# Dividing the state by the gate of its row, and loading the adjacency's transpose, in a graph diffusion kernel

## The edit

The state is kept divided by its row's gate, so the matrix on its right side is N = adj plus the diagonal 1/gate terms, without the gate. M, transposed, is N transposed times the gate per row. N of rows 1 to 3 is the loaded adjacency with its diagonal block added; its transpose is made the same way from a transposed copy that the host lays out and that is loaded too (adj is 1 MB; rows 1 to 3 now come twice, 768 KB more). Row 0 alone is transposed by TensorE. The diagonals of rows 1 and 2 are added by GpSimd, those of rows 0 and 3 by VectorE. The bias rows, G and rstd are divided by the gate, and the last state is multiplied by it. GpSimd makes the terms of C with odd k and more than one power of R, in pairs of a scaling and an addition, and adds them in at the end; VectorE keeps the even ones. The order of the queues of ScalarE, VectorE and TensorE changes. The core of the diff:

```diff
-            sp.dma_start(adj_sb[:, 0:T, :], adj_column0).then_inc(shell_in[0], 16)
-            sp.dma_start(adj_sb[:, T:2 * T - 1, :], adj_row0).then_inc(row_in, 16)
-            sp.dma_start(mats[:], matrices).then_inc(mats_in, 16)
-            for s in range(1, T):
-                lo, hi = shell_start[s], shell_start[s] + len(shells[s])
-                sp.dma_start(adj_sb[:, lo:hi, :], adj_shells[s]).then_inc(shell_in[s], 16)
+            sp.dma_start(N0_sb[:, 0:T], adj_column0).then_inc(column_in, 16)
+            sp.dma_start(N0_sb[:, T:], adj_row0).then_inc(row_in, 16)
+            sp.dma_start(fc_sb, fc_w).then_inc(fc_in, 16)
+            for k in range(1, T - 1):
+                sp.dma_start(NT_sb[:, k - 1], adjT_rows[k]).then_inc(adjT_in[k], 16)
+                sp.dma_start(N_sb[:, k - 1], adj_rows[k]).then_inc(adj_in[k], 16)
             for b in range(NB):
                 sp.dma_start(xs[:, b], x_rows[b]).then_inc(x_in[b], 16)
             sp.dma_start(b_rows[:], fc_b.partition_broadcast(P)).then_inc(b_in, 16)
+            sp.dma_start(NT_sb[:, T - 2], adjT_rows[T - 1]).then_inc(adjT_in[T - 1], 16)
+            sp.dma_start(N_sb[:, T - 2], adj_rows[T - 1]).then_inc(adj_in[T - 1], 16)
+            sp.dma_start(fcT, fc_wT).then_inc(fcT_in, 16)
...
+            pool.wait_ge(diag_set, 1)
+            for k in (1, 2):
+                nc.gpsimd.tensor_tensor(diag_blocks[:, k - 1, :], ident[:], diag[:, k:k + 1].to_broadcast([P, P]),
+                                        ALU.mult).then_inc(diag_blocks_set, 1)
+            for k in (1, 2):
+                own = slice(k * P, (k + 1) * P)
+                pool.wait_ge(diag_blocks_set, k)
+                pool.wait_ge(adjT_in[k], 16)
+                nc.gpsimd.tensor_tensor(NT_sb[:, k - 1, own], NT_sb[:, k - 1, own], diag_blocks[:, k - 1, :],
+                                        ALU.add).then_inc(NT_ready[k], 1)
+                pool.wait_ge(adj_in[k], 16)
+                nc.gpsimd.tensor_tensor(N_sb[:, k - 1, own], N_sb[:, k - 1, own], diag_blocks[:, k - 1, :],
+                                        ALU.add).then_inc(N_ready[k], 1)
+
+
+            odd_steps = [0]
+
+            def odd_first(k):
+                nc.gpsimd.tensor_scalar(odd[:, ODD.index(k), :], R[:, 1, :], DT * comb(k + 1, k), 1.0, ALU.mult,
+                                        ALU.mult).then_inc(odd_chain, 1)
+                odd_steps[0] += 1
+
+            def odd_more(k, j):
+                tile = odd_term[:, j % 2, :]
+                pool.wait_ge(odd_chain, odd_steps[0])
+                nc.gpsimd.tensor_scalar(tile, R[:, j, :], DT * comb(k + j, k), 1.0, ALU.mult, ALU.mult).then_inc(odd_chain, 1)
+                pool.wait_ge(odd_chain, odd_steps[0] + 1)
+                nc.gpsimd.tensor_tensor(odd[:, ODD.index(k), :], odd[:, ODD.index(k), :], tile, ALU.add).then_inc(odd_chain, 1)
+                odd_steps[0] += 2
+
+            pool.wait_ge(R_set, 3)
+            for k in ODD:
+                odd_first(k)
+            odd_more(5, 2)
...
+            pool.wait_ge(b_in, 16)
+            for t in range(T):
+                nc.gpsimd.tensor_tensor(b_ungated[:, t, :], b_rows[:], ungate[:, t:t + 1].to_broadcast([P, P]),
+                                        ALU.mult).then_inc(b_ungated_set, 1)
+
+            pool.wait_ge(R_set, 4)
+            for k, most in ((3, 4), (1, 6)):
+                for j in range(2, most + 1):
+                    odd_more(k, j)
+            pool.wait_ge(odd_chain, odd_steps[0])
+            pool.wait_ge(C_chain, FR_READ[1])
+            nc.gpsimd.tensor_tensor(C[:, 1, 1:GIANT, :], C[:, 1, 1:GIANT, :], odd[:], ALU.add).then_inc(odd_added, 1)
...
-                nc.gpsimd.tensor_tensor(xq[:, t], q[:, t, :, GIANT - 1, :], xs[:, :, t, :], ALU.add).then_inc(xq_set, 1)
+                nc.gpsimd.tensor_scalar(gated_q[:, t], q[:, t, :, GIANT - 1, :], gate[:, t:t + 1], 1.0, ALU.mult,
+                                        ALU.mult).then_inc(gated_q_set, 1)
+                pool.wait_ge(gated_q_set, t + 1)
+                nc.gpsimd.tensor_tensor(xq[:, t], gated_q[:, t], xs[:, :, t, :], ALU.add).then_inc(xq_set, 1)
...
+            def n_high(k):
+
+                if k:
+                    act.wait_ge(N_ready[k], 1)
+                    rows = N_sb[:, k - 1]
+                else:
+                    act.wait_ge(N_ready[0], 1)
+                    act.wait_ge(row_in, 16)
+                    rows = N0_sb[:, T - 1:].rearrange("p t d -> p (t d)")
+                nc.scalar.activation(N_hi[:, k], rows, ACT.Copy, accum_out=u_col[:, k:k + 1]).then_inc(N_hi_set, 1)
+
+            def mt_high(k):
+
+                act.wait_ge(gate_set, 1)
+                act.wait_ge(NT_ready[k], 1)
+                nc.scalar.activation(MT_hi[:, k], NT_sb[:, k - 1], ACT.Copy, scale=gate[:, k:k + 1]).then_inc(MT_hi_set, 1)
...
-            l_column(0)
             act.wait_ge(R_done, 3)
             nc.scalar.activation(R[:, 3:5, :], ps_tp[1][:, 0:2 * P], ACT.Copy).then_inc(R_set, 1)
-            l_high(0)
-            l_column(1)
-            l_row(1)
-            l_high(1)
-            lt_high(1)
+            n_high(0)
             act.wait_ge(R_done, 4)
             nc.scalar.activation(R[:, 5:9, :], ps_tp[1][:], ACT.Copy).then_inc(R_set, 1)
-            l_column(2)
-            l_row(2)
-            l_high(2)
-            lt_high(2)
-            l_high(3)
+            for k in range(1, T - 1):
+                mt_high(k)
+                n_high(k)
+            mt_high(T - 1)
+            act.wait_ge(eps_set, 1)
             act.wait_ge(ln_chain, 6)
-            nc.scalar.activation(std[:], var_eps[:], ACT.Sqrt).then_inc(std_set, 1)
-            lt_high(3)
+            nc.scalar.activation(std[:], spread[:], ACT.Sqrt, scale=0.25, bias=eps[:]).then_inc(std_set, 1)
+            n_high(T - 1)
+            act.wait_ge(minus_mean_set, 1)
             for t in range(T):
                 nc.scalar.activation(centered[:, t, :], xs[:, 1, t, :], ACT.Identity,
                                      bias=minus_mean[:, T + t:T + t + 1]).then_inc(centered_set, 1)
+            l2_high(0)
             for t in range(T):
                 act.wait_ge(centered_set, t + 1)
                 if t == 0:
                     act.wait_ge(ln_chain, 11)
                 ins = nc.scalar.activation(normed[:, 1, t, :], centered[:, t, :], ACT.Copy, scale=rstd[:, T + t:T + t + 1])
             ins.then_inc(normed1_set, 1)
+            x0_high(0)
+            l2_high(1)
             b_rows_whole()
             x0T_whole(0)
+            x0T_whole(1)
+            x0_high(1)
+            l2_high(2)
+            first_s_high(0)
+            l2_high(3)
+            first_s_high(1)
             x0T_high(0)
-            x0T_whole(1)
             x0T_high(1)
-            x0_high(0)
-            x0_high(1)
-            l2_high(0)
-            l2_high(1)
-            first_s_high(0)
-            l2_high(2)
-            first_s_high(1)
-            l2_high(3)
             z_high(0)
-            act.wait_ge(C_chain, C_COMPLETE[0])
+            act.wait_ge(G_set, 16)
+            for t in range(T):
+                nc.scalar.activation(G_ungated[:, t].rearrange("p (j d) -> p j d", d=D), G[:, :, 1, :], ACT.Copy,
+                                     scale=ungate[:, t:t + 1]).then_inc(G_ungated_set, 1)
+            act.wait_ge(C_chain, C_COMPLETE)
             nc.scalar.activation(C_hi[:, 0], C[:, 0], ACT.Copy).then_inc(C_hi_set, 1)
             z_high(1)
-            act.wait_ge(C_chain, C_COMPLETE[1])
+            act.wait_ge(odd_added, 1)
...
+            def transpose_n0():
+
+                pe.wait_ge(ident_set, 1)
+                pe.wait_ge(column_in, 16)
+                for r in range(T - 1, -1, -1):
+                    if r == 0:
+                        pe.wait_ge(N_ready[0], 1)
+                    ins = nc.tensor.transpose(ps_st[0][:, r * P:(r + 1) * P], N0_sb[:, T - 1 - r, :], ident[:])
+                ins.then_inc(NT0_done, 1)
...
+                pe.wait_ge(MT_lo_set, T)
+                nc.tensor.matmul(ps_acc[m][:], N_hi[:, k, rows], MT_lo[:, k, :], start=False, stop=False)
+                pe.wait_ge(N_lo_set, T)
+                nc.tensor.matmul(ps_acc[m][:], N_lo[:, k, rows], MT_hi[:, k, :], start=False, stop=True).then_inc(L2T_done, 1)
...
-            pe.wait_ge(ident_set, 1)
-            transpose_l(0)
+            transpose_n0()
             powers_of_r(3, 4, 1, 4)
             fr(0)
-            l2_high_part(0)
-            transpose_l(1)
-            l2_low_parts(0)
-            transpose_l(2)
-            l2_high_part(1)
-            l2_low_parts(1)
-            transpose_l(3)
-            l2_high_part(2)
-            l2_low_parts(2)
-            fr(1)
+            for k in range(T - 1):
+                l2_high_part(k)
+                l2_low_parts(k)
+            l2_high_part(T - 1)
+            for m in range(T):
+                l2_last(m)
             b_power_rows()
```

(172 more changed lines are left out.)

116 lines of the change are left out of this document (34 added, 82 removed).

## What the kernel has to compute

```python
h = relu(layernorm(x))                       # x: 16 x 512 x 128
x0 = h
h = einsum('bnd,ed->bne', h, fc_w) + fc_b
w_eff = w * clip(d, 0, 1) @ w.T              # 128 x 128
for _ in range(8):                           # Euler steps, dt = 1/8
    ax = einsum('nm,bmd->bnd', adj, h)       # adj: 512 x 512
    f = sigmoid(alpha)[:, None] * 0.5 * (ax - h) + h @ w_eff - h + x0
    h = h + dt * f
out = x + h
```

## Baseline

| | before |
| --- | --- |
| time, median of 3 runs | 68.99 us (68.95 to 69.14) |
| profiled execution, its own time | 68.73 us |
| its span, slowest core | 66.9 us |
| TensorE matmuls, busy | 63.4 us (95%) |
| VectorE, busy | 49.3 us (74%) |
| ScalarE, busy | 26.9 us (40%) |
| GpSimd, busy | 9.5 us (14%) |

### Its profile

How to read it: one execution, slowest core, us unless ns; L and a number is a source line. 1 busy time by engine, 2 the same in 40 slices (tenths; PEclk the granted TensorE clock), 3 DMA queues, 4 the chain that set the end, 5 groups by cost and what they waited for, 6 DMA issues and landing times.

```text
span 66.9 us, 1145 instructions; the slowest of 8 cores (66.3 to 66.9 us)
## 1 busy us (share of the span) xinstructions
PE 63.4 (95%) x404; PEld 54.6 (82%) x404; DVE 49.3 (74%) x138; ACT 26.9 (40%) x61; POOL 9.5 (14%) x36
## 2 busy tenths in 40 slices
PE   5999999999999999999999999999999999999940
PEld 5986448778848898888999878888899999999930
DVE  0427759998999999999999908998792860890550
ACT  5771449964947993950603000221020630440000
POOL 4380000285400000000000000444040000000000
PEclk9999999999999999999999999999999999999999
DMA  0768960000000092000000000000000000000062
GB/s 0 200 102 263 287 221 25 0 10 0 5 0 2 5 242 71 0 0 0 0 10 0 0 0 0 0 0 0 0 0 0 0 10 0 0 0 0 0 211 102
DMA packets 2177, 2.96 MB, mean 44 GB/s; under 512 B 244, under 2 KB 1532, under 8 KB 2172
## 3 DMA queue, kind: packets, MB, share of 16 engines
q1 hardware_dynamic: 2172, 2.89, 15.1%
HBM read 2.36 MB, written 0.53 MB: 43 GB/s over the span
## 4 chain that ended last, share of the span: by engine, by line
PE 81%; DMA 10%; SPq 2%; DVE 1%; issue 1%
PE ps_acc L367 11%; PE ps_acc L366 11%; PE ps_acc L365 11%; DMA adj_sb<-adj_shell 10%; PE ps_tp L365 6%; PE ps_tp L367 5%; PE ps_tp L366 5%; PE ps_acc L412 4%; PE ps_acc L415 4%; PE ps_st L367 4%; PE ps_st L365 4%; PE ps_st L366 4%; PE ps_acc L407 3%; PE ps_tp L450 3%; PE ps_st L399 2%; PE ps_st L428 2%
## 5 line engine op out<-in xcount | busy, mean ns | idle before, releaser
L305 ACT ACTIVATE S_hi<-S 128x256 fp32r<-128x256 f32 x12 | 5.0, 418 | 18.9 <-DVE S L666 18.9
L365 PE MATMUL ps_acc<-S_hi,L2T_hi 128*128 128x256 f32 x32 | 8.9, 277 | 0.0
L366 PE MATMUL ps_acc<-S_lo,L2T_hi 128*128 128x256 f32 x32 | 8.9, 277 | 0.0
L367 PE MATMUL ps_acc<-S_hi,L2T_lo 128*128 128x256 f32 x32 | 8.9, 277 | 0.0
L567 DVE TENSOR_TENSOR S_lo<-S,S_hi 128x256 fp32r<-128x256 f32 (+1 forms) x14 | 6.9, 507 | 0.3 <-ACT S_hi L305 0.3
L239 POOL TENSOR_TENSOR xq<-q,xs 128x256 f32<-128x256 f32 x4 | 3.0, 738 | 28.9 <-DVE q L656 28.9
L366 PEld LDWEIGHTS ps_acc<-S_lo,L2T_hi 128*128 128x128 f32 x32 | 6.0, 188 | 0.0
L365 PEld LDWEIGHTS ps_acc<-S_hi,L2T_hi 128*128 128x128 f32 x32 | 6.0, 188 | 0.0
L367 PEld LDWEIGHTS ps_acc<-S_hi,L2T_lo 128*128 128x128 f32 x32 | 6.0, 188 | 0.0
L690 DVE SCALAR_TENSOR_TENSOR C<-R,C 128x128 f32<-128x128 f32 x25 | 5.6, 283 | 0.1
L371 PE MATMUL ps_acc<-const-bfloat16-1.0 128*128 128x128 bf16 x36 | 4.3, 299 | 0.8 <-PEq L827 0.8
(11 more groups left out here) (149 smaller groups left out, 162.9 us busy)
## 6 DMA issues: line engine op xcount, KB each, us to landing
xs<-x_rows SPq DMA_DIRECT2D x2, 256.0 KB, 6.7
G<-b_kept SPq DMA_DIRECT2D x1, 512.0 KB, 4.4
out<-y SPq DMA_DIRECT2D x4, 128.0 KB, 1.9
adj_sb<-adj_shell SPq DMA_DIRECT2D x1, 320.0 KB, 6.7
adj_sb<-adj_column SPq DMA_DIRECT2D x1, 256.0 KB, 2.6
adj_sb<-adj_row SPq DMA_DIRECT2D x1, 192.0 KB, 4.5
adj_sb<-adj_shell SPq DMA_DIRECT2D x1, 192.0 KB, 6.7
mats<-matrices SPq DMA_DIRECT2D x1, 128.0 KB, 5.6
```

The lines of the kernel that those rows point to most:

```text
L305: nc.scalar.activation(S_hi[(s + 1) % 2][:, t], S[:, t], ACT.Copy).then_inc(S_hi_set, 1)
L365: nc.tensor.matmul(o, a[0], b[0], start=start, stop=False)
L366: nc.tensor.matmul(o, a[0], b[1], start=False, stop=False)
L367: return nc.tensor.matmul(o, a[1], b[0], start=False, stop=stop)
```

## A guess before measuring

TensorE's queue was taken to bound: 2.2 us of room, less 1.5 us waiting for row 3 and 0.2 us later, nets 0.5 us. Forecast 68.4 us, range 67.2 to 69.4; chances 0.62 faster, 0.14 same, 0.24 slower.

## Measured

Run time went up by 6.8%.

The changed kernel takes 73.69 us (median of 4 runs, 73.47 to 73.88) where the kernel before took 68.97 us (68.84 to 69.14). The ratio is 1.0681, with an interval of 1.0635 to 1.0726: slower by 4.7 us, outside the range that was forecast. The profiled execution took 73.47 us and its longest core spans 71.7 us. In some executions of any of these kernels one or more cores take 1 us or more longer for no reason in the kernel; the ratios leave such runs out.

A forecast was written before the change was run, and what follows sets the result against it.

The forecast's parts named there:

- The transposes leave the queue: TensorE's queue: the transposes of rows 1 to 3 go, 0.66 + 0.49 + 0.44 = 1.59 us off the chain.
- The gap ahead of the second pass: TensorE, L squared: after the first high pass (8.28, about 0.92 us) it stood about 0.69 us until the transposes at 9.89.
- The room: TensorE before Z: removed transposes plus the removed stand, about 2.2 us that could be gained at most.
- TensorE would wait 1.5 us ahead of row 3: L squared: TensorE ready at 16.6, row 3's high half behind late statistics and square root at about 18.1.
- GpSimd's part until the square root: GpSimd from the statistics' end (15.3) to the variance's end (17.2): some 2 us, one step shorter than the earlier 2.9.
- The stages after it would lose only 0.2 us: Transposes of x0 and first S: waiting for ScalarE and VectorE's eight C terms, put at 0.2 us.
- a wait was priced by its length: TensorE ahead of row 3: the 1.5 us wait was taken off the 2.2 us room as 1.5 us, leaving 0.7.
- Everything from step 0 on was taken to be unchanged: Euler steps to the end: the sum held no gain or loss for them.
- The odd C terms on GpSimd and the scaled biases on ScalarE cost nothing: GpSimd and ScalarE queues: this work has until after Euler step 0, so 0 us was counted.
- The longer load costs nothing: Adjacency load, now longer: 0 us was counted, since row 3 comes before its use.

The follow-up runs named there:

- the statistics earlier: Changed kernel with VectorE's eight first-power C terms and first product put behind the statistics, three more terms behind the bias products: 71.27 us, ratio 1.0341 to the kernel before.

## Afterwards

### Why the prediction was wrong

68.4 us were forecast, 0.5 us faster; the kernel became 4.7 us slower, 73.69 us. The main cause is that VectorE finishes the layer norm's statistics about 2.6 us later (15.5 instead of 12.9 us), behind eight terms of C (2.1 us) and three more low halves (2.0 us), less 1.6 us of row making and waiting that went. By that TensorE stands 2.1 us ahead of row 3 of L squared, some core's clock is halved for 3.4 us afterwards, and the work after it starts late. With the eight C terms put behind the statistics the kernel took 71.27 us, half of the loss back: no core's clock fell, and a core at full clock started Z 1.1 us earlier. A second, separate cause is that the tiles have moved in SBUF and the Euler steps' matmuls are slower by it, 1.3 us.

- **The transposes leave the queue, worth 1.59 us.** Right. They are gone and the passes follow one another. The gap ahead of the second pass, counted as 0.69 us, gave only 0.3: the second pass began at 9.60 us, where the transposes had begun at 9.89, as the first high pass holds TensorE for 1.3 us and not the 0.92 that was counted (its record is 1.49 us long in both kernels, that of the other passes 1.07 to 1.19). The room was 1.9 us and not 2.2.
- **TensorE would wait 1.5 us ahead of row 3.** Right in mechanism, too small in size: TensorE was ready at 16.87 (forecast 16.6), the statistics ended at 15.5 (15.3). That time was met by luck: four more C terms and two low halves were counted, 2.4 us, where eight and three stand, 4.1 us, and the 1.6 us that left the queue were not counted. But GpSimd's part until the square root took 2.6 us where 1.9 was forecast, its addition on 128x16 values alone 0.9 us and a square on 128x8 0.7 us, and the row came at 19.1 us instead of 18.1. The wait was 2.1 to 2.2 us.
- **The stages after it would lose only 0.2 us.** Too small. The C terms that VectorE makes later, behind the normalization, hold the second half of the first state back by 0.4 us, the normalized rows come 3.0 us later than before (rstd, the factor that normalizes them, ends at 20.6 us for 17.55), and Z started at 26.93 us on a core with full clock, against 25.62 before, where about 25.1 was forecast. With row 3 put ahead of the square root, the wait there fell to 0.5 us but Z still started at 26.6 us, since TensorE then stood 0.9 us for the normalized rows: the same late statistics, one stage on.
- **The step that failed outright: a wait was priced by its length.** The sum had no term for the clock. After the stand of 2.1 us one core in the profiled run was granted 0.50 for 3.4 us, and in each of the other runs four or five cores had as low a mean clock; the one in the profiled run ended 2.0 us after core 0, which kept the full clock, and it sets the time. With 18 small matmuls of constants in the gap, and a wait of 1.0 to 1.4 us still there, every core kept the full clock and the kernel took 71.99 us, 1.7 us less. The change had itself taken real work out of that place: before, the product of the last powers of R with fc_w, 0.95 us, came right behind the nine passes; now it stands behind the transposes of x0, though its input was there at 8.6 us. Whether it would have filled the gap well enough was not tried.
- **Everything from step 0 on was taken to be unchanged.** Wrong. The same matmuls came every 0.120 us for 0.1136. In the kernel before, 64 unused bytes ahead of the state's tiles alone, which bring the high halves of L2T and of the state to 88,832 instead of 88,768 bytes apart, made the interval 0.120 us and the time 70.0 us for 68.72. Moving both by 32 bytes did nothing in either kernel (68.77 and 73.51 us). The changed kernel with a 64-byte tile declared ahead of L2T instead of behind it took 72.58 us, and its matmuls came every 0.1178 us on six cores and every 0.1136 us on two. That the layout is the cause is shown; why, and what makes cores with one layout differ, is open.
- **The odd C terms on GpSimd and the scaled biases on ScalarE cost nothing.** As far as the traces show, no wait of TensorE on undisturbed cores ends in them. On core 3, where all was late, step 0 waited 0.3 us for a low half of Z that came behind other passes of VectorE, after ScalarE's late halves. One of those passes took 1.37 us instead of 0.67 while GpSimd added the odd terms to C (31.74 to 32.76), so there a cost of them is not excluded. The tail grew by 0.23 us, with the last pass on VectorE now a scaled addition of 0.48 us instead of 0.42.
- **The longer load costs nothing.** True in the kernel as changed, but only because the C terms hid it: with these moved away, VectorE on the longest core waited 1.2 us for row 2, whose transpose took 6.9 us from issue to landing.

By size, from the forecast: Z 1.8 us later than forecast, 1.3 us from the matmul interval and 0.2 from the tail, 2.0 from the clock of the slowest core; together 5.3 us, which is the distance from 68.4 to 73.7.

### What to carry to other kernels

When work is taken out of the engine that bounds, look at what its next operands wait for: here passes put ahead of one small chain (statistics, a square root, rstd) in in-order queues cost more than the transposes had. A stand of the matmul engine on an eight-core program can cost more than its own length, since one core whose clock drops afterwards sets the time; where the wait was left, filler matmuls gave back 1.7 us. And when tiles are added or resized, compare the interval of equal matmuls before and after: in the kernel before, 64 bytes cost 1.3 us with no wait anywhere.

### What the runs showed of the hardware

- After a stand of 2.1 us at full clock, TensorE was granted 0.50 for 3.41 us on one core of eight, and 1.00 on the seven others, whose stands there were 1.0 to 2.4 us long: whether it falls differs from core to core and run to run, and the length of the stand alone did not tell. With 18 filler matmuls no core fell in four runs, nor did one with the wait shortened by an earlier order of VectorE, where four cores still waited 1.1 to 1.7 us.
- The interval of back-to-back 128x256 float32r matmuls, each with a new 128x128 stationary operand, changed with the layout, the instructions being the same. By the distance of the two operands' tiles, worked out from the tiles' sizes in the order of their declaration, it was 0.1136 us at 88,768 bytes and 0.120 us at 88,832 and at 97,024 on all eight cores, and at 96,960 it was 0.1178 us on six cores and 0.1136 us on two; 128x512 matmuls of the q terms stayed at 0.232 us.
- Small GpSimd operations vary: the addition of 128x16 values took 0.59 us in the kernel before, 0.92 in the changed one and 1.12 with the statistics earlier, in each of the last two beside VectorE passes over C, and in the kernel before beside a VectorE pass that makes a low half. That one slows the other was not tested.
